# An FP4 feed-forward and a three-way bf16 split, written without loops and with some work moved between engines

## The edit

The FP4 feed-forward loses its hardware loop: every chunk is written out, with its own constants. On VectorE the inverse scale's correction and the multiplication become one instruction, the exponent's max-and-scale becomes a Relu on ScalarE (with a bias; the constant is added back in the next two VectorE instructions), and the hidden values' last multiplication moves from GpSimd to VectorE. GpSimd keeps the gate product alone. VectorE begins the next chunk's z before the hidden values and ends it between their two halves. The gate and up buffers hold whole chunks of four tiles. The split also loses its loop over batches; the rotation's add moves from VectorE to GpSimd, every second subtraction goes to VectorE, projections without rotation are copied by ScalarE, and the buffers grow (6 slots for 4, 4 rotation buffers for 2, 4 PSUM slots for 2).

```diff
+                        def offset_z(c):
+                            act.wait_ge(z_begun, (c + 1) * CUT)
+                            nc.scalar.activation(z_e[:, c % 2, :], z_e[:, c % 2, :], ACT.Relu, bias=minus_half_step[:, 0:1],
+                                                 scale=HALF_STEP).then_inc(z_offset, 1)
+
+                        def offset_h(c):
+                            act.wait_ge(h_begun, (c + 1) * CUT)
+                            nc.scalar.activation(h_e[:], h_e[:], ACT.Relu, bias=minus_half_step[:, 0:1],
+                                                 scale=HALF_STEP).then_inc(h_offset, 1)
...
+                        layer_norm(0)
+                        layer_norm(1)
+                        offset_z(0)
+                        offset_z(1)
+                        copy_z(0)
+                        layer_norm(2)
+                        gates(0)
+                        copy_z(1)
+                        for c in range(NC):
+                            if c + 2 < NC:
+                                offset_z(c + 2)
+                            if c:
+                                copy_hidden(c - 1)
+                            if c + 1 < NC:
+                                gates(c + 1)
+                            offset_h(c)
+                            if c + 3 < NC:
+                                layer_norm(c + 3)
+                            if c + 2 < NC:
+                                copy_z(c + 2)
+                        copy_hidden(NC - 1)
...
+                        def scaled(chain, x, u, e, amax, inv, n):
+                            blocks = x.rearrange("p (n k) -> p n k", k=FB)
+                            chain(nc.vector.tensor_reduce(amax, blocks, AX.X, ALU.max, apply_absolute_value=True))
+                            chain(nc.vector.tensor_scalar(amax, amax, 1.0 / 6.0, 1e-12, ALU.mult, ALU.max))
+                            chain(nc.vector.reciprocal(inv, amax))
+                            chain(nc.vector.scalar_tensor_tensor(u.rearrange("p (n k) -> p n k", k=FB), blocks, TIES_DOWN,
+                                                                 inv.unsqueeze(2).to_broadcast([P, n, FB]),
+                                                                 ALU.mult, ALU.mult))
+                            chain(nc.vector.tensor_scalar(e.bitcast(U32), u.bitcast(U32), EXPONENT, None, ALU.bitwise_and))
+
+                        def rounded(chain, u, e):
+                            chain(nc.vector.scalar_tensor_tensor(u, e, HALF_STEP, u, ALU.add, ALU.add))
+                            chain(nc.vector.scalar_tensor_tensor(u, u, -HALF_STEP, e, ALU.add, ALU.subtract))
+
+                        def begin_z(c):
                             dve.wait_ge(normed, (c + 1) * CT)
-                            quantize(Chain(dve, z_chain, c * STEPS), z[:, s, :], z_u[:], z_e[:], z_max[:], z_inv[:],
-                                     BANK // FB)
+                            scaled(Chain(dve, z_begun, c * CUT), z[:, c % 2, :], z_u[:, c % 2, :], z_e[:, c % 2, :],
+                                   z_max[:, c % 2, :], z_inv[:, c % 2, :], BANK // FB)
+
+                        def end_z(c):
+                            dve.wait_ge(z_offset, c + 1)
+                            chain = Chain(dve, z_ended, c * Z_END)
+                            rounded(chain, z_u[:, c % 2, :], z_e[:, c % 2, :])
+                            chain(nc.vector.tensor_tensor(z[:, c % 2, :].rearrange("p (n k) -> p n k", k=FB),
+                                                          z_u[:, c % 2, :].rearrange("p (n k) -> p n k", k=FB),
+                                                          z_max[:, c % 2, :].unsqueeze(2).to_broadcast([P, BANK // FB, FB]),
+                                                          ALU.mult))
+
+                        def begin_h(c):
+                            dve.wait_ge(h_mul, (c + 1) * MULS)
+                            wait(dve, h_turned, c - 1)
+                            scaled(Chain(dve, h_begun, c * CUT), hid[:, c % 2, :], h_u[:, c % 2, :], h_e[:],
+                                   h_max[:, c % 2, :], h_inv[:], CF // FB)
+
+                        def end_h(c):
+                            dve.wait_ge(h_offset, c + 1)
+                            chain = Chain(dve, h_ended, c * H_END)
+                            rounded(chain, h_u[:, c % 2, :], h_e[:])
+                            if c:
+                                add(c - 1)
+                            blocks = h_u[:, c % 2, :].rearrange("p (n k) -> p n k", k=FB)
+                            chain(nc.vector.tensor_tensor(blocks, blocks,
+                                                          h_max[:, c % 2, :].unsqueeze(2).to_broadcast([P, CF // FB, FB]),
+                                                          ALU.mult))
...
-                        quantize_z(0, 0)
-
-                        def step(c, s):
-                            if is_chunk(c + 1):
-                                quantize_z(c + 1, 1 - s)
-                            if is_chunk(c - 2):
-                                add(c - 2)
-
-                            dve.wait_ge(h_mul, FREE + (c + 1) * CT)
-                            if not isinstance(c, int) or c > 1:
-                                dve.wait_ge(h_quantized, FREE + (c - 1))
-                            quantize(Chain(dve, h_chain, c * H_STEPS), hid[:, s, :], h_u[:, s, :], h_e[:],
-                                     h_max[:, s, :], h_inv[:], CF // FB, finish=False)
-                        chunk_steps(dve, step, 2, NC - 2)
-                        add(NC - 2)
+                        begin_z(0)
+                        begin_z(1)
+                        end_z(0)
+                        end_z(1)
+                        for c in range(NC):
+                            if c + 2 < NC:
+                                begin_z(c + 2)
+                            begin_h(c)
+                            if c + 2 < NC:
+                                end_z(c + 2)
+                            end_h(c)
                         add(NC - 1)
+                        dve.wait_ge(x_added, NC)
 
                     @block.gpsimd
                     def _(pool):
-                        free(pool, h_mul, h_quantized)
-
-                        def hidden(c, s):
-                            if not isinstance(c, int) or c > 1:
-
-                                pool.wait_ge(h_turned, FREE + (c - 1))
+                        for c in range(NC):
+                            wait(pool, h_begun, (c - 1) * CUT)
                             for k in range(CT):
+                                row = slice(k * FI, (k + 1) * FI)
                                 pool.wait_ge(gate_done, c * CT + (k + 1))
-                                pool.wait_ge(up_copied, FREE + c * CT + (k + 1))
-                                nc.gpsimd.tensor_tensor(hid[:, s, k * FI:(k + 1) * FI], gate[:, k % 2, :],
-                                                        up[:, k % 2, :], ALU.mult).then_inc(h_mul, 1)
...
+                        turn_z(0)
+                        gate_up(0)
+                        turn_z(1)
+                        for c in range(NC):
+                            if c:
+                                turn_hidden(c - 1)
+                            if c + 1 < NC:
+                                gate_up(c + 1)
+                            if c:
+                                down(c - 1)
+                            if c + 2 < NC:
+                                turn_z(c + 2)
+                        turn_hidden(NC - 1)
+                        down(NC - 1)
...
-            units = [(job, half) for half in range(2) for job in jobs]
+            units = [(b, job, half) for b in range(B) for half in range(2) for job in jobs]
             NU = len(units)
-            DEPTH = 4
-            assert NU % DEPTH == 0
-            rot = lb("rot", [P, 2, 2, BANK])
+            DEPTH = 6
+            TURNS = 4
+            PSUM_SLOTS = 4
+            LAG = 3
+            rot = lb("rot", [P, TURNS, 2, BANK])
...
-            def second_difference(e, engine, b, n):
-                s = n % DEPTH
-                e.wait_ge(part1_done, b * NU + (n + 1))
-                engine.tensor_tensor(parts[:, s, 2, :], rest[:, s, :], parts[:, s, 1, :],
-                                     ALU.subtract).then_inc(part2_done[n % 2], 1)
...
+                    for n, (b, job, half) in enumerate(units):
+                        if n >= PSUM_SLOTS:
+                            if rope(n - PSUM_SLOTS):
+                                pe.wait_ge(rotated, 2 * ropes(n - PSUM_SLOTS + 1))
+                            else:
+                                pe.wait_ge(part0_done, n - PSUM_SLOTS + 1)
+                        at = 2 * (n % PSUM_SLOTS)
+                        last = nc.tensor.matmul(bank(at), job["w"], job["x"](b, half), start=True, stop=True)
...
+                        if n >= LAG:
```

(145 more changed lines are left out.)

193 lines of the change are left out of this document (56 added, 137 removed).

## The program it belongs to

```python
def fp4_quant_dequant(x):            # blocks of 16 along the last dim
    xb = x.reshape(shape[:-1] + (shape[-1] // BLOCK, BLOCK))
    scale = jnp.maximum(jnp.max(jnp.abs(xb), axis=-1, keepdims=True) / 6.0, jnp.float32(1e-12))
    idx = jnp.searchsorted(_MID, jnp.abs(xb / scale))
    return (_GRID[idx] * jnp.sign(xn) * scale).reshape(shape)

gate = fp4_linear(x, w_gate)         # 128 -> 352; both operands quantized
y = fp4_linear(x, w_up)              # 128 -> 352
h = jax.nn.silu(gate) * y
return fp4_linear(h, w_down)         # 352 -> 128
```

## Baseline

| what | before |
|---|---|
| time, median of 3 runs (lowest to highest) | 2434.66 us (2429.97 to 2437.1) |
| the profiled execution's own time, and its span | 2438.61 us, 2436.8 us |
| VectorE, ScalarE, GpSimd, TensorE busy in the span | 1663.8, 1270.0, 484.0, 1871.5 us |
| 1200 to 1260 us (second FP4 stage): VectorE, ScalarE, GpSimd, TensorE busy | 56.27, 19.01, 22.18, 30.48 us |
| 1500 to 1560 us (second split): VectorE, ScalarE, GpSimd, TensorE busy | 51.13, 24.24, 40.26, 44.57 us |
| first and last start of the hidden values' quantization (two stages of 8 chunks) | 67.9 and 1318.7 us |
| stores of the first split issued; of the second | 286.5 to 334.6 us; 1454.6 to 1670.1 us |
| VectorE on 128 x 1408: max of blocks, multiply, exponent mask, exponent max and scale (medians or single) | 1.61, 1.63, 0.89, 0.89 us |
| TensorE granted clock, 1200 to 1260 and 1500 to 1560 us | 0.80, 0.91 |

### Its profile

How to read it: one execution, slowest core, us unless ns; L and a number is a source line. 1 busy time by engine, 2 the same in 40 slices (tenths; PEclk the granted TensorE clock), 3 DMA queues, 4 the chain that set the end, 5 groups by cost and what they waited for, 6 DMA issues and landing times. The chain is left out here.

```text
span 2436.8 us, 34378 instructions
## 1 busy us (share of the span) xinstructions
PE 1871.5 (77%) x10773; PEld 815.6 (33%) x10773; DVE 1663.8 (68%) x2755; ACT 1270.0 (52%) x2627; POOL 484.0 (20%) x606
## 2 busy tenths in 40 slices
PE   1554659999999999667455577774789999999974
PEld 1343312222222222135344442221334444444423
DVE  5895568999999999232897348885356666666613
ACT  1331616888888888623332524441346566565632
POOL 2433230000000000141333327663000000000002
PEclk9876768999999999879787569886779999999976
DMA  1000130101010100100000104444423343333211
GB/s 47 1 0 24 38 93 16 32 19 32 19 32 19 32 23 15 47 11 0 1 0 1 33 20 143 142 142 137 132 69 96 113 119 108 113 104 112 62 47 35
DMA packets 80708, 135.75 MB, mean 56 GB/s; under 512 B 16312, under 2 KB 65358, under 8 KB 72864
## 3 DMA queue, kind: packets, MB, share of 16 engines
q1 hardware_dynamic: 77900, 132.82, 19.1%
q10 hardware_dynamic: 2656, 1.05, 0.2%
HBM read 88.44 MB, written 45.38 MB: 55 GB/s over the span
## 5 line engine op out<-in xcount | busy, mean ns | idle before, releaser
L1330 ACT ACTIVATE p_probs<-banks 128x512 f32<-128x512 f32 (+3 forms) x1792 | 875.3, 554 | 319.2 <-PE banks L1235 308.4
L1235 PE MATMUL banks<-p_q,p_k 51*128 51x512 bf16 (+8 forms) x2560 | 711.3, 353 | 32.9 <-issue 17.4
L1290 DVE TENSOR_REDUCE p_rowmax<-banks 128x1 f32<-128x1024 f32 x512 | 603.2, 1220 | 50.7 <-PE banks L1211 35.6
L1211 PE MATMUL banks<-p_k,p_q 48*128 48x512 bf16 (+4 forms) x1792 | 529.8, 371 | 66.7 <-DMA p_k<-second_k_parts 26.9
L1294 DVE CUSTOM_DVE_ANT_0 p_masked_scores<-banks,p_unmasked 128x896 f32<-128x896 f32 (+7 forms) x512 | 380.9, 757 | 264.2 <-issue 211.2
L1253 PE MATMUL banks<-p_probs,p_v 128*32 128x512 f32 (+3 forms) x3584 | 432.3, 559 | 6.2 <-ACT p_outs L1303 5.4
L1235 PEld LDWEIGHTS banks<-p_q,p_k 51*128 51x128 bf16 (+2 forms) x2560 | 232.3, 97 | 523.0 <-ACT p_probs L1330 335.7
L1211 PEld LDWEIGHTS banks<-p_k,p_q 48*128 48x128 bf16 (+1 forms) x1792 | 130.4, 97 | 220.5 <-DVE p_rowmax L1290 68.4
L686 ACT CAST p_parts<-p_whole 128x512 bf16<-128x512 f32 x96 | 59.3, 618 | 167.5 <-DVE p_whole L674 166.3
L702 POOL TENSOR_TENSOR p_rest<-p_whole,p_parts 128x512 f32<-128x512 f32 x96 | 114.0, 1191 | 160.3 <-ACT p_parts L686 160.3
L582 PE MATMUL banks<-ident,p_hid 128*128 128x128 f32 (+1 forms) x192 | 44.8, 423 | 118.5 <-DVE xs L497 83.6
(11 more groups left out here) (193 smaller groups left out, 2222.7 us busy)
## 6 DMA issues: line engine op xcount, KB each, us to landing
p_q<-second_q_parts SPq DMA_DIRECT2D x96, 320.0 KB
p_k<-second_k_parts SPq DMA_DIRECT2D x96, 320.0 KB
second_k_parts<-p_parts SPq DMA_DIRECT2D x32, 384.0 KB, 2.5
second_q_parts<-p_parts SPq DMA_DIRECT2D x32, 384.0 KB, 2.6
attention_out<-p_outs SPq DMA_DIRECT2D x256, 18.0 KB
p_k<-first_k_parts SPq DMA_DIRECT2D x64, 64.0 KB
p_o_t<-attention_out SPq DMA_DIRECT2D x32, 128.0 KB
first_k_parts<-p_parts SPq DMA_DIRECT2D x32, 96.0 KB
```

The lines of the kernel that those rows point to most:

```text
L1211: last = nc.tensor.matmul(big[:, find_bank(i, n) + half, 0:w], operand(qe, s, 0, j, r, q0, q0 + P), operand(ke, s, 0, j, r, c0, c0 + w), s ...
L1235: last = nc.tensor.matmul(big[:, score_bank(slot), c0 - half * BANK:BANK], operand(ke, s, c, j, r, kt * P, (kt + 1) * P), operand(qe, s, c ...
L1290: nc.vector.tensor_reduce(rowmax[:, x, at:at + 1], src[:, 0:w], AX.X, ALU.max, negate=True).then_inc(found, FOUND)
L1330: nc.scalar.activation(probs[:, n % PROBS, heads[u % HG], c0:BANK], big[:, score_bank(slot), c0:BANK], ACT.Exp, scale=scale).then_inc(exp_ ...
```

## Timing with the edit

The kernel now needs 1.8% less time.

The changed kernel takes 2389.61 us (median of 4 runs, 2386.19 to 2390.73) against 2433.18 us (2429.97 to 2437.1) for the kernel before, run beside it: 43.6 us less, a ratio of 0.9818 with a 95% interval of 0.9803 to 0.9832.

What follows compares the result with a forecast made beforehand. VectorE was taken to set the pace of the FP4 stages. From 2434.7 us, 37 came off for those stages and 4 for the splits' batch bubbles: about 2394 us, between 2366 and 2424, with 0.84 for faster.

Steps and rivals of the forecast that it cites:

- 37 us were forecast for the FP4 stages: FP4 stages: 2.5 us saved on each of 16 chunks, 40 us, less about 3 for the longer start of two stages.
- VectorE sets the pace of an FP4 chunk: FP4 stage: VectorE busy 56.27 of 60 us, a chunk takes 20.0 us; with work taken off, 17.5 us.
- moving the last multiplication off GpSimd: FP4 chunk: ends 2.3 us lost in a VectorE addition held up by GpSimd, adds 1.63 us of VectorE work.
- loops' gaps 0.7 us a chunk: FP4 chunk: the loop's gaps, estimated at 0.7 us a chunk, close.
- comes 0.5 us late in every chunk: FP4 chunk: 0.5 us added because ScalarE's Relu stands behind gates that wait for the previous chunk's transposes.
- the gain counted 8 chunks a stage: FP4 stages: the 2.5 us saving was applied to each of 16 chunks over two stages, 40 us.
- 80 units of the split take about 220 us: Second split: rotated units rise from 2.7 to 2.95 us, 16 others fall to about 1.8; near 220 us, as before.
- the forecast's sum: Split: a rotated unit has two GpSimd operations of about 1.15 and one VectorE subtraction of 0.6 to 0.7 us.
- the 4 us forecast for the bubbles between batches: Both splits: the bubbles between batches save perhaps 4 us in all.
- The strongest way to the other side: FP4: late Relu, gates, transposes and lowered clock make 20.5 us a chunk; with split loss 2456 us; slower given 0.10.
- GpSimd's extra adds: Second split, part of the slower case: the adds moved to GpSimd cost 15 us.

## Afterwards

### Why the prediction was right, and where it was not

The forecast was 2394 us, 41 us below the kernel before; 2389.61 were measured, 43.6 below. The time came out by luck: two terms were wrong in opposite directions. 37 us were forecast for the FP4 stages and 4 for the splits; the traces show 24.1 and 22.5.

The main cause of the measured gain is the new split: with it alone in the kernel before, the kernel took 2404.54 us, 25.7 below. Most of that is the second split, 224.2 us before and 209.0 then, which the forecast held for unchanged. The rest, 18 us by difference of the runs and 24 by the traces, is the FP4 stages.

**That VectorE sets the pace of an FP4 chunk, and what is taken off it is gained**: right. After the change VectorE goes from one middle chunk to the next without a wait, in 17.93 us for 20.03. With the exponent's max-and-scale put back on VectorE alone the chunk took 19.31 us, the FP4 stages 333.0 us for 321.2, and the kernel 2402.33, 12.7 more. This is the one piece of the FP4 gain that a run shows by itself, about half of it. The other half, the new order and the joined instruction, is read from the rows; no run has it alone.

**That moving the last multiplication off GpSimd saves 2.3 us a chunk against 1.63 of new work**: wrong as a gain. Put back on GpSimd alone, the kernel took 2391.9 us, no difference clear of noise, with the steady chunk at 17.45 us for 17.93. The 2.3 us of waiting were real where the multiplication met an addition of two SBUF tiles; in the new order it meets a block maximum, an add that reads PSUM and one small step, and costs 1.2. Waiting of this kind belongs to the pair of instructions that meet, and the new order changes the pairs.

**That gate products cost as before, and loops' gaps 0.7 us a chunk**: not quite. Set side by side, the chunk of 20.03 us before and one after (17.95) give: 2.27 us saved on the addition's wait for the last multiplication, 1.61 added for that multiplication on VectorE, 1.32 saved on the exponent, 0.38 on two small instructions, 0.62 more waiting on the gate products (1.85 to 2.47), 0.34 saved on gaps (0.82 to 0.48): 2.08 in all, against 2.5 forecast. With the loops written out alone the FP4 stages took 347.3 us for 345.3: the loop itself cost nothing that shows.

**That the Relu, which does the exponent's max-and-scale on ScalarE, comes 0.5 us late in every chunk**: the place was wrong. In the middle chunks it is ready 1.9 us before it is read; in the last two VectorE waits 5.36 and 1.63 us for it. Also the gain counted 8 chunks a stage, and only the 7 steps between the chunks' block maxima shrank (135.3 to 120.2 us in the second stage), while the first came 2.6 us later.

**That 80 units of the split take about 220 us after as before**: this is the step that failed. After the change GpSimd is full, as the forecast's sum supposes (207.3 of 208.6 us), but the sum was some 10 us too high: 64 rotated units at 2.95 and 16 others at 1.8 us make 217.6. An add or subtraction of 128x512 on GpSimd takes 1.27 or 1.15 us where nothing of VectorE stands ahead, and one of VectorE's subtractions ahead adds 0.45, not its own 0.6 to 0.7. And the split before, 224.2 us long, had no engine that was always busy: VectorE worked 186.4 us of it, TensorE 161.9, GpSimd 150.0. Its rows show where time went: in 13 of 15 cases GpSimd's step from a unit without rotation to the next took 3.3 to 6.1 us, where the other steps average 2.4, and the longest are at the batch ends; the 4 us forecast for the bubbles between batches were far too few.

Writing out the loops alone gave 217.9 us for the second split. Straight order, larger buffers and ScalarE's copies of the projections without rotation, with the add and the second subtractions divided as before, gave 209.0, the same as the whole change (208.6). So the move of the add to GpSimd brought nothing in the second split (in the first, 53.6 to 50.0 us). The new division with the old buffers took 246.5 us, and the kernel 2424.47: without the larger buffers the rest of the new split gains nothing there. How the 9 us from 217.9 to 209.0 divide between the buffers, the engines no longer emptying at the end of each batch, and ScalarE's copies was not tried.

The strongest way to the other side, a chain through transposes, gates and Relu of 20.5 us a chunk, did not come; its wait for the Relu showed itself only in the two last chunks. GpSimd's extra adds, which were to cost the second split 15 us, cost it nothing once the buffers were larger.

### What to carry to other kernels

When two engines shut each other out, look at which instructions meet, not at the totals: lay VectorE's reductions and reads of PSUM beside GpSimd's long operation before moving work (0.67 and 0.69 us beside a multiplication of 2.58, as alone). When work goes to another engine, ask which engine now frees a buffer and in what order it gets there; here the same new split took 208.6 us with the larger buffers and 246.5 with the old ones, against 224.2 before. And a round trip to another engine is free only while there is other work to fill it (here no wait in the middle chunks, 7.0 us a stage in the last two), so count the last chunks by themselves.

### What the runs showed of the hardware

GpSimd and VectorE exclude each other instruction by instruction, and which VectorE instruction is hit could be read off: beside the last multiplication, put back on GpSimd (2.58 us), the block maximum took 0.67 and the add with a PSUM input 0.69, as alone; a step on 128x32 that takes 0.18 took 1.35 and ended 0.04 us after GpSimd. The Trainium skill's page "SBUF — State Buffer", section "Who interferes with whom", says the same: a VectorE instruction with at most one SBUF input, outside the 2-port modes, doesn't contend with GpSimd, and one with two SBUF inputs does. The traces agree for the block maximum and the residual add, which were not delayed, and for two SBUF inputs: an addition of 0.69 us took 2.96 beside the multiplication in the kernel before, and the three z steps of the changed kernel took 1.30 beside a gate product. The small step and the mask (1.50 for 0.89) have one SBUF input and were delayed all the same; whether they ran in one of the 2-port modes that the rule excepts, no trace here shows.

The price of one such meeting for GpSimd was smaller than the VectorE instruction itself. Behind a VectorE subtraction that takes 0.68 us alone, GpSimd's 128x512 add took 1.72 us for 1.27 without one, and its subtraction 1.60 for 1.15: 0.45 in both cases.
